# Four PSUM banks for the scores by query, one pair of banks for the scores by key

### What does this kernel compute?

```python
x = x + 0.5 * ffn(_layernorm(x))
# attention of _layernorm(x):
qkv = x @ Wqkv + bqkv
scores = jnp.einsum('bhid,bhjd->bhij', q, k) * scale
scores = scores + alibi_causal_bias(s, NUM_HEADS)     # -inf for keys behind the query
attn = jax.nn.softmax(scores, axis=-1)
out = jnp.einsum('bhij,bhjd->bhid', attn, v)
return out @ Wo + bo
x = x + 0.5 * ffn(_layernorm(x))
```

### What does the change do?

The scores by query turn through four banks (0, 1, 4, 5), and `score_q` waits for the row maximum of the fourth tile back instead of the second. The scores by key have one pair of banks (2, 3), and `score_k` waits for the exponential of the step before instead of the one before that. Order and number of all instructions stay as they are.

```diff
--- before.py
+++ after.py
@@ -894,6 +894,7 @@
             ORDER = (0, 2, 1, 3)
             by_query = lambda j: (j // (2 * TPB) * 2 + j % 2, j // 2 % TPB)
             by_key = lambda k: (k // 2, k % 2)
+            query_bank = (bank[0], bank[1], bank[4], bank[5])
             sum_rows = lambda n: oT[D::32, n % NO, :]
             of = lambda i: slice(i * TPB, (i + 1) * TPB)
 
@@ -1181,10 +1182,10 @@
                     c, i = by_query(j)
                     if j == 0:
                         pe.wait_ge(stack_loaded[g], n // QG * 64 + 64)
-                    if n * U + j >= 2:
-                        pe.wait_ge(s("max"), n * U + j - 1)
+                    if n * U + j >= 4:
+                        pe.wait_ge(s("max"), n * U + j - 3)
                     at, pair = c % 2 * HALF, 2 * g + c // 2
-                    pe.matmul(bank[j % 2][:, 0:(i + 1) * P], stacks[0][at:at + HALF - 1, pair, i * P:(i + 1) * P],
+                    pe.matmul(query_bank[j % 4][:, 0:(i + 1) * P], stacks[0][at:at + HALF - 1, pair, i * P:(i + 1) * P],
                               stacks[1][at:at + HALF - 1, pair, 0:(i + 1) * P], start=True, stop=True)\
                       .then_inc(s("scores_q"), 1)
 
@@ -1202,9 +1203,9 @@
                     W, pair = SEQ - j * P, 2 * g + pl
                     if k == 0:
                         pe.wait_ge(max_placed[n % 2], n // 2 * 32 + 32)
-                    if n * KS + k >= 2:
-                        pe.wait_ge(s("exp"), n * KS + k - 1)
-                    o = [bank[2 + k % 2 * 2 + half] for half in range(2)]
+                    if n * KS + k >= 1:
+                        pe.wait_ge(s("exp"), n * KS + k)
+                    o = [bank[2 + half] for half in range(2)]
                     rows = [slice(half * HALF, half * HALF + HALF) for half in range(2)]
                     for half in range(2):
                         pe.matmul(o[half][:, 0:W], stacks[1][rows[half], pair, j * P:(j + 1) * P],
@@ -1434,8 +1435,7 @@
                     act.wait_ge(s("scores_k"), n * KS + k + 1)
                     if pl == 0 and n:
                         act.wait_ge(s("weighed"), (n - 1) * TPB + j + 1)
-                    first = 2 + k % 2 * 2
-                    act.activation(probs[j][:, 2 * pl:2 * pl + 2, :], banks[:, first:first + 2, 0:SEQ - j * P],
+                    act.activation(probs[j][:, 2 * pl:2 * pl + 2, :], banks[:, 2:4, 0:SEQ - j * P],
                                    ACT.Exp, scale=0.25).then_inc(s("exp"), 1)
 
                 def copy_o(n):
@@ -1600,7 +1600,7 @@
                         dve.wait_ge(filled[before_[0]], before_[1] + 1)
                     if n * U + j >= 3:
                         dve.wait_ge(s("max"), n * U + j - 2)
-                    dve.tensor_tensor_reduce(junk[:, (n * U + j) % 3, 0:W], bank[j % 2][:, 0:W], maskq[:, SEQ - W:], 1.0,
+                    dve.tensor_tensor_reduce(junk[:, (n * U + j) % 3, 0:W], query_bank[j % 4][:, 0:W], maskq[:, SEQ - W:], 1.0,
                                              -3e38, ALU.add, ALU.max, mx[:, n % 2, i, c:c + 1]).then_inc(s("max"), 1)
 
                 def invert(n):
```

### What does the profiler show before the change?

One profiled execution on the slowest core, in us unless ns is written; L12 is line 12 of the kernel. 1 busy time (PEld: TensorE's weight loads), 2 busy tenths in 40 slices (PEclk: granted clock), 3 DMA queues, 4 the chain that ended last, 5 costly groups with the idle time before them and its releaser, 6 DMA issues.

```text
span 996.3 us, 22336 instructions
## 1 busy us (share of the span) xinstructions
PE 737.2 (74%) x5722; PEld 441.8 (44%) x5722; DVE 613.2 (62%) x1961; ACT 444.4 (45%) x974; POOL 331.1 (33%) x356
## 2 busy tenths in 40 slices
PE   2222199998999935768888998887249999999930
PEld 2222066555655622233344454344226666666620
DVE  6898055555655556577767677637415566665547
ACT  2634055554555524245536544451025555555510
POOL 3777623333333322201101160333623333333320
PEclk9999999999999977788988898798569999999975
DMA  9773525555444334622120243245343333333248
GB/s 305 278 252 137 186 74 158 166 165 164 140 127 138 93 121 130 223 68 76 51 65 19 63 143 118 85 137 183 138 129 88 92 94 96 97 97 93 73 144 279
DMA packets 120111, 131.63 MB, mean 132 GB/s; under 512 B 39596, under 2 KB 101525, under 8 KB 119864
## 3 DMA queue, kind: packets, MB, share of 16 engines
q1 hardware_dynamic: 101656, 91.11, 30.2%
q0 software_dynamic: 13728, 34.64, 9.7%
q10 hardware_dynamic: 4608, 4.46, 1.3%
HBM read 69.54 MB, written 64.21 MB: 134 GB/s over the span
## 4 chain that ended last, share of the span: by engine, by line
PE 47%; SPq 13%; DVE 13%; issue 12%; POOL 6%; DMA 4%; ACT 3%; ACTq 2%; DVEq 0%; POOLq 0%
PE banks L406 13%; PE banks L428 7%; POOL x_rows L332 6%; PE banks L1232 4%; SPq L218 3%; PE banks L1187 3%; SPq L231 3%; PE banks L1277 3%; SPq L217 2%; PE banks L415 2%; DVE X L726 2%; SPq L229 2%; PE banks L388 2%; PE banks L402 2%; DVE pbh L1603 2%
## 5 line engine op out<-in xcount | busy, mean ns | idle before, releaser
L340 POOL DMA_INDIRECT y_rows<-y,goal x158 | 155.7, 986 | 313.8 <-ACT y L498 299.5
L406 PE MATMUL banks<-w1s,rT 128*128 x948 | 233.3, 383 | 0.0
L688 DVE TENSOR_SCALAR pbh<-banks 128x256 f32<-128x256 f32 x158 | 67.1, 425 | 196.9 <-ACT pbh L484 196.7
L1603 DVE CUSTOM_DVE_ANT_0 pbh<-banks,maskq 128x128 bf16<-128x128 f32 (+3 forms) x256 | 115.5, 488 | 53.0 <-PE banks L1187 42.9
L1438 ACT ACTIVATE w2s<-banks 128x1024 f32<-128x1024 f32 (+3 forms) x128 | 87.9, 700 | 117.2 <-PE banks L1218 113.9
L406 PEld LDWEIGHTS banks<-w1s,rT 128*128 128x128 f16 x948 | 93.6, 99 | 96.3 <-issue 3.4
L428 PE MATMUL banks<-w2s,hsT 128*128 x948 | 129.2, 273 | 0.0
L484 ACT ACTIVATE pbh<-banks 128x256 f32<-128x256 f32 x158 | 60.7, 384 | 122.7 <-PE banks L406 122.7
L477 ACT ACTIVATE rT<-banks 128x512 f16<-128x512 f16 x158 | 93.5, 592 | 37.8 <-PE banks L388 37.2
L491 ACT ACTIVATE hsT<-pbh 128x256 f16<-128x256 f32 x158 | 65.8, 417 | 71.6 <-DVE pbh L696 71.6
L428 PEld LDWEIGHTS banks<-w2s,hsT 128*128 128x128 f16 x948 | 92.3, 98 | 8.7
(11 more groups left out here) (238 smaller groups left out, 1056.7 us busy)
## 6 DMA issues: line engine op xcount, KB each, us to landing
row<-x_rows SPq DMA_DIRECT2D x158, 128.0 KB
arena<-in_w SPq DMA_DIRECT2D x16, 512.0 KB, 6.1
w1s<-y_rows SPq DMA_DIRECT2D x16, 512.0 KB, 4.8
arena<-y_rows SPq DMA_DIRECT2D x16, 512.0 KB, 7.7
qk_split<-w1s SPq DMA_DIRECT2D x48, 128.0 KB
arena<-qk_split SPq DMA_DIRECT2D x64, 96.0 KB, 2.3
w_lent<-w1s SPq DMA_DIRECT2D x22, 256.0 KB
w1s<-w_lent SPq DMA_DIRECT2D x11, 512.0 KB, 4.1
```

The costliest lines, as they stand in the source:

```text
L340: pool.indirect_dma_start(y_rows[m], bass.IndirectOffsetOnAxis(ap=goal[:, c, :], axis=0), y[:, n % NY, :], None, bounds_check=K * T - 1, o ...
L406: mm = pe.matmul(o, rT[:, n % 2, 2 * r + k, :], w1s[:, bass.ds(e, 1), k, w, :], start=False, stop=(k == HC - 1 and w == 1))
L1603: dve.tensor_tensor_reduce(junk[:, (n * U + j) % 3, 0:W], bank[j % 2][:, 0:W], maskq[:, SEQ - W:], 1.0, -3e38, ALU.add, ALU.max, mx[:, n % ...
```

### How fast was the old version?

| what | value |
|---|---|
| time, median of 3 runs | 997.3 us (996.3 to 997.33) |
| the profiled execution | 997.99 us, span 996.3 us |
| busy over the span | PE 737.2 us, DVE 613.2 us, ACT 444.4 us, POOL 331.1 us |
| `take_max` (L1603) | 256 instructions, 403.1 to 650.4 us, 488 ns each, 115.5 us |
| idle of DVE ahead of them | 53.0 us, of which 42.9 us until a `score_q` matmul |
| `exp` (L1438) | 128 instructions, 425.6 to 674.2 us, 700 ns each, 87.9 us |
| idle of ACT ahead of them | 117.2 us, of which 113.9 us until a `score_k` matmul |
| PE busy, 440 to 460 us | 15.39 of 20 us |
| PE busy, 560 to 580 us | 19.15 of 20 us |

### Did it help?

New time over old: 0.974, so faster.

The kernel got faster: 974.2 us against 997.8 us (medians of 10 runs each), a ratio of 0.974 with a 95% interval of 0.970 to 0.979. I had forecast 1004 us and a slower kernel.

The account below looks back on a forecast made before the run. It took TensorE's program order in the attention to bound the kernel. Terms of -4, +7, +3 and +2 us gave +8 us, less about 1 us for slack elsewhere: 1004 us, range 992 to 1015 us, slower.

Parts of the forecast that it names:

- The stretch of scores ahead of the loop: Ahead of the attention loop: tiles made ahead would fill part of gaps like VectorE's idle 2.36 us; -4 us.
- The added waits for exponentials: Attention loop: +7 us over some 6 quiet units, +3 us over 10 with projections, +2 us over the last two.
- Two more banks let TensorE go on for one step and no further.: Scores by query behind a burst of other VectorE work: the longest wait, 3.3 us, would not all come back.
- net loss of 1.2 us for a quiet unit: Quiet units: delays reach almost 2 us, earlier release of query scores gives back the rest; about +1.2 us each.
- The way to the other side: Attention loop: waits for maxima pace it, half of 28.8 us returns, net 9 us, 988 us; chance of faster 0.28.

### Why was the prediction wrong?

I forecast 1004 us (992 to 1015) and slower; the kernel took 974.2 us, 2.6% faster than before.

**The main cause.** TensorE runs in program order. With two banks for the scores by query it stood still whenever VectorE, held up by other work (3.25 us at a time of adding the experts' rows, for one), was two row maxima behind: 28.8 us between 400 and 620 us, at most 3.3 us at a time. With four banks this is 5.5 us, at most 1.7 us at a time. That paid in two ways, and the two are of the same order. TensorE reached its next work sooner, and its granted clock fell to 1.2 GHz less often: the mean over the 16 units of the attention loop (4 sequences by 4 groups of heads, numbered 0 to 15) rose from 0.88 to 0.97. The four banks alone are worth about 33 us, and the single pair of banks for the scores by key, in place of two pairs, takes back about 7.5 us.

That the waits for maxima are the cause was shown by putting them back. With two banks for the scores by query and the single pair kept, the kernel took 1009.4 us, against 974.2 us for the whole change. That the clock itself costs time, and does not only go along, was shown in this same slower kernel. With every wait kept and 80 matmuls of constants added in front of those behind VectorE's bursts, it took 1001.1 us, 8.3 us less. Where the gain sits was looked for by letting only half of the tiles wait for the maximum of the fourth tile back. The eight units with bursts of other VectorE work or a low clock were worth 1.8% alone (986.4 us). The other half alone was worth nothing measurable (1006.0 us), but the last 1.5% came only with both.

**How much is clock and how much is wait.** Four stretches ran the same code with the same waits at two clocks in different kernels (unit 15: 11.54 and 9.91 us; unit 4: 20.61 and 18.10; unit 3, at 0.88 and 1.00: 14.70 and 13.08; unit 5, at 0.91 and 1.00: 19.00 and 17.63). In sum they lost 7.1 us for 20.9 us spent at 1.2 GHz, 0.34 us for each (the time at 1.2 GHz is the length times twice what the clock lacks to 1.00). The scores ahead of the loop, which took 22.5 us at 0.77 and 25.9 us at 0.60 with the same code and waits, give 0.33. Summed over the units, the loop spent about 58 us at 1.2 GHz before (249.0 us long) and 14 us after (224.1 us long), so the estimate for the clock is 44 times 0.34, 15 us. The rest of the gain, about 10 us of the loop and 4.3 us ahead of it, is from shorter waits, net of what the single pair costs. Against the kernel with the single pair alone (255.5 us for the loop) the same working gives 15 us for the clock and about 21 us for the waits. That both parts are there is shown; how large each is stays an estimate.

**Step by step.**
- The stretch of scores ahead of the loop: forecast 4 us less, measured 4.3 us less in the traces (22.5 to 18.2 us). Right, and it is not the clock: in another kernel with the wait four tiles back there the stretch took 18.5 us with as much of it at 1.2 GHz as in the kernel before (10.4 us).
- The added waits for exponentials: forecast +12 us, which in the quiet units (those without projections) was already net of some return from the earlier scores by query. With the single pair alone the kernel took 1009.4 us, 0.75% more (0.35 to 1.14%), about 7.5 us. Right in kind and too large: the second step of a quiet unit did wait 1.06 us (forecast 1.2), but quiet unit 3 took 13.08 us with the single pair alone against 13.12 us before.
- "Two more banks let TensorE go on for one step and no further." This held: behind the 3.25 us burst TensorE got one step further, and the wait fell from 3.30 to 1.74 us.
- The step that failed is the price put on this. The forecast gave back 4 us ahead of the loop and about 0.8 of the 2 us in each of 6 quiet units, some 9 us, and so got a net loss of 1.2 us for a quiet unit. The four banks gave back about 33 us. Quiet unit 3, at full clock in all three kernels, went from 13.12 us before to 13.08 us with the single pair alone and to 11.46 us with the four banks, 1.7 us less where 1.2 us more was forecast.
- The sum had no term at all for the clock, and took every duration as fixed. The page of the kernel before shows a granted clock of 7 or 8 tenths in most slices of the attention, where most slices of the other stages have 9. Nearly a quarter of the loop's time (58 of 249 us) was spent at 1.2 GHz, and less of that is worth an estimated 15 us of the gain.
- The way to the other side that I named, half of the 28.8 us coming back, net of losses 9 us and 988 us, had the right mechanism for the waits. It was nearer, and still too small for want of the clock.

The Trainium skill, in TensorE: Matmul & The Clock Gate, section "A second HAM failure mode: psum-queue depth-cycling", says that where TensorE "micro-idles between MM groups" as it turns through PSUM banks, the clock oscillates between half and full rate, and that the cost is in falling and recovering between bursts. The traces agree in that the clock went between 0.50 and 1.00 several times in one loop. That there are small pauses does not suffice here: the new kernel waits 31.8 us for exponentials between 400 and 620 us, at most 1.1 us at a time, and still ran its last fourteen units at 1.00.

**What stays open.** What exactly brings a fall of the clock is not settled by these runs. Waits of over 2 us for a maximum stand in units 0, 1, 4 and 5 of the kernel before only. Units 7, 11, 12 and 13, which gave 17.9 of the 24.9 us, fell behind shorter ones: unit 7 during a wait of 0.67 us, with one of 0.41 us some 2 us earlier, and unit 12 behind one of 1.34 us. And long waits passed without a fall: one of 2.35 us in unit 4 of the kernel before, and with the single pair alone 2.12 and 2.93 us in units 4 and 5, which ran at 1.00. Why the two halves of the longer reach are worth more together than apart is seen only in single units (the clock fell elsewhere). Units 0 and 1 still run at 0.66 and 0.88 in the kernel after. In unit 1 the clock falls during the wait of 1.74 us; in unit 0 it falls at about 423 us, well ahead of the wait of 1.70 us that ends at 429.2 us. Whether these can be kept up too was not tried.

### What carries over to other kernels?

Total idle time of TensorE does not price a wait: here TensorE stood still as long after the change as before (265.4 and 259.1 us), in other and mostly shorter waits, and the kernel got 2.6% faster. Where the granted clock of a stage is below full, look at what TensorE waited for ahead of each fall, one long wait or a few short ones, and price the time at 1.2 GHz behind them. Give spare PSUM banks to the pair of engines in which one has long bursts of other work; the pair with short, regular steps can do with a single set, for a price (7.5 us here) that a small run can measure alone.

### What did the runs show of the hardware?

- Added matmuls that nobody reads made a kernel faster (8.3 us for 80 matmuls of 512 columns): put where TensorE would have stood still, they raised the mean granted clock of the attention units from 0.89 to 0.96.
- Half clock does not cost half of the time: with the same code and waits, 1 us spent at 1.2 GHz cost 0.34 us on average (0.24 to 0.46 in the four stretches). That part of each stretch waits for other engines is the likely reason, and was not tested.
- The length of a single wait did not tell whether the clock would fall: it fell during a wait of 0.67 us in unit 7 of the kernel before, and stayed at 1.00 through waits of 2.12 and 2.93 us in units 4 and 5 with the single pair alone.
- At full clock with the same waits most units take nearly the same time in different kernels (11.56 us for unit 12 twice, 9.91 us for unit 15 twice; unit 7 is an exception with 15.82 and 15.08 us). The scatter of the whole runs, 994.6 to 1007.0 us for the kernel before, is of the size of a few falls of the clock (1.4 to 2.5 us each in the four stretches). Not all of it lies in the attention: in the seven traces the first row maximum, with the same code ahead of it, comes at 400.8 to 407.9 us.
